# A three-pass graph kernel: where the second pass places the last stages of the first, and two of its eight row slots

**Trace summary.** One profiled execution on the slowest core, in us unless ns is written; L12 is line 12 of the kernel. 1 busy time (PEld: TensorE's weight loads), 2 busy tenths in 40 slices (PEclk: granted clock), 3 DMA queues, 4 the chain that ended last, 5 costly groups with the idle time before them and its releaser, 6 DMA issues.

```text
span 994.1 us, 11330 instructions
## 1 busy us (share of the span) xinstructions
PE 931.9 (94%) x3457; PEld 629.1 (63%) x3457; DVE 725.9 (73%) x859; ACT 564.5 (57%) x626; POOL 289.9 (29%) x356
## 2 busy tenths in 40 slices
PE   7899999999997888899999589999999999999995
PEld 2355555555554664566666467777878787878783
DVE  3579888888886643777776786797679875987760
ACT  4675585585574442666665346943595349543432
POOL 1125225225314122666665730120112011201011
PEclk9899999999998999999999799999999999999998
DMA  9997777776702549799999999989777987798600
GB/s 310 364 379 227 248 244 226 240 252 216 222 0 85 183 166 346 225 367 364 357 361 211 211 199 215 201 180 215 146 160 159 217 175 142 159 209 168 141 12 15
DMA packets 233065, 211.66 MB, mean 213 GB/s; under 512 B 7384, under 2 KB 171244, under 8 KB 233020
## 3 DMA queue, kind: packets, MB, share of 16 engines
q1 hardware_dynamic: 224048, 205.55, 78.5%
q10 hardware_dynamic: 8492, 4.21, 1.6%
q0 software_dynamic: 480, 1.38, 0.4%
HBM read 206.91 MB, written 4.19 MB: 212 GB/s over the span
## 4 chain that ended last, share of the span: by engine, by line
PE 45%; issue 18%; POOL 17%; DVE 7%; ACT 4%; SPq 4%; DMA 3%; POOLq 0%; ACTq 0%; DVEq 0%
PE ps L1334 11%; PE ps L1329 11%; PE ps L1328 11%; PE ps L1358 4%; DVE ml L1209 3%; POOL ln L720 3%; POOL ln L723 3%; POOL t L745 3%; POOL ln L725 2%; DMA ring<-in_adj_dram 2%; PE ps L632 2%; SPq L456 2%; POOL ln L721 2%; PE ps L1365 1%; PE ps L1268 1%
## 5 line engine op out<-in xcount | busy, mean ns | idle before, releaser
L632 PE MATMUL ps<-ring,xs 128*128 128x512 f32 x512 | 233.0, 606 | 10.8 <-DMA ring<-in_adj_dram 10.8
L1431 ACT ACTIVATE mh<-ring 128x2048 fp32r<-128x2048 f32 x64 | 122.8, 1918 | 145.0 <-PE ps L1334 129.3
L1531 DVE STREAM_TRANSPOSE ring<-ring 128x2048 f32<-128x2048 f32 x64 | 147.7, 2307 | 46.7 <-ACT ring L1440 35.7
L1538 DVE TENSOR_TENSOR ml<-ring,mh 128x2048 fp32r<-128x2048 f32 x64 | 147.5, 2305 | 40.6 <-ACT mh L1431 40.6
L632 PEld LDWEIGHTS ps<-ring,xs 128*128 128x128 f32 x512 | 96.8, 194 | 122.9 <-issue 103.6
L1209 DVE TENSOR_TENSOR ml<-ring,mh 128x1024 fp32r<-128x1024 f32 x96 | 121.2, 1308 | 57.6 <-ACT mh L1064 56.8
L720 POOL TENSOR_TENSOR ln<-mv,lnc 128x4 f32<-128x4 f32 x32 | 32.1, 1003 | 404.4 <-DVE mv L769 404.4
L887 DVE TENSOR_TENSOR acc<-acc,ring 128x2048 f32<-128x2048 f32 x48 | 135.5, 2823 | 17.2 <-DMA ring<-in_adj_dram 12.9
L1064 ACT ACTIVATE mh<-ring 128x1024 fp32r<-128x1024 f32 x96 | 98.7, 1057 | 37.8 <-PE ps L1259 26.6
L1328 PE MATMUL ps<-mh,x1h 128*128 128x512 f32 x256 | 109.9, 429 | 5.8 <-DVE x1l L1412 5.8
L1328 PE MATMUL ps<-mh,vh 128*128 128x512 f32 x256 | 101.4, 396 | 4.8 <-ACT mh L1431 4.8
(11 more groups left out here) (170 smaller groups left out, 1366.1 us busy)
## 6 DMA issues: line engine op xcount, KB each, us to landing
ring<-in_adj_dram SPq DMA_DIRECT2D x119, 1024.0 KB, 6.2
ring<-in_adj_dram SPq DMA_DIRECT2D x260, 256.0 KB, 5.3
xp<-in_x_dram SPq DMA_DIRECT2D x16, 256.0 KB, 7.3
xs<-in_x_dram SPq DMA_DIRECT2D x8, 256.0 KB, 9.0
x_rows<-z ACTq DMA_DIRECT2D x8, 256.0 KB, 6.2
self<-in_L_gnn_x_dram SPq DMA_DIRECT2D x16, 128.0 KB, 3.7
ring<-x_rows SPq DMA_DIRECT2D x8, 256.0 KB, 6.3
xp<-x_rows SPq DMA_DIRECT2D x8, 256.0 KB, 6.6
```

Source lines behind the costliest of these rows:

```text
L632: last = pe.matmul(ps[:, par, :], xs[:, k, :], ring[:, q, b * PANEL:(b + 1) * PANEL], start=(k == 0), stop=(every_edge and k == CHUNKS - 1 ...
L1431: act.activation(pieces(mh, q), turned_slot(q), ACT.Copy).then_inc(hi3, 1)
L1531: dve.transpose(turned_slot(q).rearrange("p (t g c) -> p g t c", t=BLK, c=SQ), ring[:, q % ROW_SLOTS, :].rearrange("p (g t c) -> p g t c", ...
L1538: dve.tensor_tensor(pieces(ml, q), turned_slot(q), pieces(mh, q).bitcast(FP32), ALU.subtract).then_inc(lo3, 1)
```

**Timings so far.**

| what | us |
|---|---|
| time, median of 3 (lowest, highest) | 995.02 (994.47, 997.28) |
| the profiled execution's own time | 996.03 |
| its span in the profile | 994.1 |
| TensorE busy in the span | 931.9 |
| VectorE / ScalarE / GpSimd busy | 725.9 / 564.5 / 289.9 |
| mean granted TensorE clock (1 is 2.4 GHz) | 0.976 |
| TensorE busy on stages of panels 6 and 7 from 304 to 388 us: second layer / first layer (two lines) / hT / sums / own rows | 7.2 / 2.4 + 2.4 / 2.3 / 1.0 / 0.6 |
| TensorE idle for a load from 300 to 420 us | 1.9 |

**Task.**

```python
A = M / (jnp.sum(M, axis=0, keepdims=True) + EPS)
mask = A > THRESH
W = jnp.where(mask, A, 0.0)
T = h @ W_in + b_in
weighted_sum = jnp.einsum('ji,jd->id', W, T)
...
agg = agg @ W_out + b_out
out = agg + (h @ W_self + b_self)
...                                   # layer norm, gamma, beta
h = _layer(node_features, mobility_matrix, W_in1, ...)   # pass 1 (128 -> 256)
h = jax.nn.relu(h)
h = _layer(h, mobility_matrix, W_in2, ...)               # pass 2 (256 -> 128)
...
x = _layernorm(x + _L0_gnn_ref(x, adj, ...))
# pass 3: ax = a @ x for x and for x2, three small layers each, a merge, and a layer norm
```

**Modification.**

`ORDER2` puts slot 6 of panel 0 behind slot 5, and slots (0,7), (1,6) behind (1,5); slot (1,7) comes inside panel 2. `LOADS2` follows. The stages of panels 6 and 7 move, mostly to later halves of panels 0 and 1. VectorE computes the layer norm factors of panel 7, by a shift seed and three Newton steps, in place of GpSimd. In pass 1 three stages move one slot earlier in the steady panels. The first layer norms of pass 2 are placed anew for panels 2 to 5. The buffer `accf` moves to the second group of tiles.

```diff
-FIRST_PAIR = tuple((0, q) for q in range(SPLIT)) + tuple((1, q) for q in range(SPLIT)) + \
-    tuple((p, q) for p in range(2) for q in range(SPLIT, SLOTS))
-ORDER2 = FIRST_PAIR + tuple((p, q) for p in range(2, PANELS) for q in range(SLOTS))
-LOADS2 = tuple((1, q) for q in range(SPLIT)) + ((2, 0), (2, 1), (2, 2), (2, 3), (1, 6), (2, 4), (1, 7), (2, 5), (2, 6),
-                                                (2, 7)) + tuple((p, q) for p in range(3, PANELS) for q in range(SLOTS))
+ORDER2 = tuple((0, q) for q in range(7)) + tuple((1, q) for q in range(6)) + ((0, 7), (1, 6)) + \
+    tuple((2, q) for q in range(4)) + ((1, 7),) + tuple((2, q) for q in range(4, 8)) + \
+    tuple((p, q) for p in range(3, PANELS) for q in range(SLOTS))
+LOADS2 = tuple((1, q) for q in range(7)) + tuple((2, q) for q in range(6)) + ((1, 7), (2, 6), (3, 0), (3, 1), (3, 2), (2, 7)) \
+    + tuple((3, q) for q in range(3, 8)) + tuple((p, q) for p in range(4, PANELS) for q in range(SLOTS))
...
 pe_pass1:
-                    if post and q == 3:
+                    if post and q == (3 if second_panel else 2):
                         stage_own(p - 1, 1 - par)
-                    if post and q == 5:
+                    if post and q == (5 if second_panel else 4):
                         stage_layer1(p - 1)
...
 (the same for copies on ScalarE, 4 -> 3, and layer1 on VectorE, 6 -> 5)
...
+        def dve_factors(dve, steps, out_sem, moments, f):
+
+            v, hv, t, y, nm = f[:, 0, :], f[:, 1, :], f[:, 2, :], f[:, 3, :], f[:, 4, :]
+            steps.did(dve.tensor_scalar(v, moments[:, :, 1], LN_EPS, None, ALU.add))
+            steps.settle()
+            steps.did(dve.tensor_scalar(y.bitcast(I32), v.bitcast(I32), -0.5, RSQRT_SEED, ALU.mult, ALU.add))
+            steps.did(dve.tensor_scalar(hv, v, -0.5, None, ALU.mult))
+            steps.settle()
+            for _ in range(3):
+                steps.did(dve.tensor_tensor(t, y, y, ALU.mult))
+                steps.settle()
+                steps.did(dve.tensor_tensor(t, t, hv, ALU.mult))
+                steps.settle()
+                steps.did(dve.scalar_tensor_tensor(y, t, 1.5, y, ALU.add, ALU.mult))
+                steps.settle()
+            dve.scalar_tensor_tensor(nm, moments[:, :, 0], -1.0, y, ALU.mult, ALU.mult).then_inc(out_sem, 1)
...
 act_pass2 (h = 2 * q + half; before: after slot n of the old order, n = 0, 1, 3, 9, 10, 15):
+                    if (p, h) == (0, 3):
+                        normalise1(PANELS - 2)
+                    if (p, h) == (0, 6):
+                        relus1(PANELS - 2)
+                    if (p, h) == (0, 10):
+                        copies1(PANELS - 1, 1)
+                    if (p, h) == (1, 7):
+                        normalise1(PANELS - 1)
+                    if (p, h) == (1, 9):
+                        relus1(PANELS - 1)
+                    if (p, h) == (2, 2):
+                        copy_y(0)
...
 pool_pass2:
-            pool_factors1(pool, S1, steps1, PANELS - 1)
...
 dve_pass2 (before: n = 0, 3, 5, 12):
+                    if (p, h) == (0, 2):
...
+                        edge1(PANELS - 1, 1)
+                    if (p, h) == (0, 9):
+                        layer2(PANELS - 2, 0)
+                    if (p, h) == (1, 1):
+                        layer1(PANELS - 1, 1)
+                        dve.wait_ge(S1.stats_ready, PANELS)
+                        dve_factors(dve, steps, S1.factors, mv, ln)
+                    if (p, h) == (1, 11):
+                        layer2(PANELS - 1, 1)
...
 pe_pass2 (before: n = 1, 2, 3, 4, 10, 11, 15):
+                    if (p, h) == (0, 3):
+                        stage_hT(PANELS - 2)
+                    if (p, h) == (0, 7):
+                        stage_layer2(PANELS - 2)
+                        stage_own(PANELS - 1, 1)
+                    if (p, h) == (0, 10):
+                        stage_layer1(PANELS - 1)
+                    if (p, h) == (1, 7):
+                        stage_hT(PANELS - 1)
+                    if (p, h) == (1, 9):
+                        stage_layer2(PANELS - 1)
```

More of the change, by code:

```diff
@@ L55 @@
 NODES2 = (7, 0, 1, 2, 3, 5, 4, 6)
-FIRST_PAIR = tuple((0, q) for q in range(SPLIT)) + tuple((1, q) for q in range(SPLIT)) + \
-    tuple((p, q) for p in range(2) for q in range(SPLIT, SLOTS))
-ORDER2 = FIRST_PAIR + tuple((p, q) for p in range(2, PANELS) for q in range(SLOTS))
-LOADS2 = tuple((1, q) for q in range(SPLIT)) + ((2, 0), (2, 1), (2, 2), (2, 3), (1, 6), (2, 4), (1, 7), (2, 5), (2, 6),
-                                                (2, 7)) + tuple((p, q) for p in range(3, PANELS) for q in range(SLOTS))
+ORDER2 = tuple((0, q) for q in range(7)) + tuple((1, q) for q in range(6)) + ((0, 7), (1, 6)) + \
[3 more added lines that the diff above has]
+    + tuple((3, q) for q in range(3, 8)) + tuple((p, q) for p in range(4, PANELS) for q in range(SLOTS))
+WHOLE_AT = {pq: n + 1 for n, pq in enumerate(pq for pq in ORDER2 if pq[1] >= SPLIT)}
 ROW_SLOTS = 4
@@ L221, in gnn_program @@
         acc = sb("acc", [P, SLOTW], where=first)
-        accf = sb("accf", [P, PANEL], where=first)
         junk_a = sb("junk_a", [P, SLOTW], I8, where=first)
@@ L231, in gnn_program @@
         t1 = sb("t1", [P, BLK, H], where=second)
+        accf = sb("accf", [P, PANEL], where=second)
         hT = sb("hT", [P, 2, PANEL], where=second)
@@ L712, in panel @@
                         relus(p - 2)
-                    if post and q == 4:
+                    if post and q == (4 if second_panel else 3):
                         copies(p - 1, 1 - par)
@@ L908, in panel @@
                         layer2(p - 2, par)
-                    if post and q == 6:
+                    if post and q == (6 if second_panel else 5):
                         layer1(p - 1, 1 - par)
@@ L1016, in ring_free @@
             if q >= SPLIT:
-                eng.wait_ge(whole2, p * WHOLE + (q - SPLIT) + 1)
+                eng.wait_ge(whole2, WHOLE_AT[p, q])
             else:
@@ L1030, in copy_y @@
             def copy_y(r):
-                act.wait_ge(whole2, (r + 1) * WHOLE)
+                act.wait_ge(whole2, WHOLE_AT[r, SLOTS - 1])
                 if r >= 1:
@@ L1066, in act_pass2 @@
                     h = 2 * q + half
-                    if p >= 3 and h == 1:
-                        norm_a(p - 2)
[L1069 to L1073, removed]
-                        norm_b(p - 2)
[L1075 to L1086, removed]
+                    if (p, h) == (0, 3):
[10 more added lines that the diff above has]
+                        copy_y(0)
+                    if (p, h) == (2, 9):
+                        norm_a(0)
+                    if (p, h) == (2, 11):
+                        copy_y(1)
+                    if (p, h) == (3, 1):
+                        norm_b(0)
+                    if p >= 3 and h == 3:
+                        copy_y(p - 1)
+                    if (p, h) in ((3, 6), (4, 4), (5, 3)) or p >= 6 and h == 1:
+                        norm_a(p - 2)
+                    if (p, h) == (4, 1):
+                        norm_b(1)
+                    if (p, h) == (5, 0):
+                        norm_b(2)
+                    if p >= 5 and h == 11:
+                        norm_b(p - 2)
         def pool_factors2a(pool, steps, r):
@@ L1212, in dve_pass2 @@
                     h = 2 * q + half
-                    if p == 2 and h == 1:
+                    if (p, h) == (0, 2):
+                        dve.wait_ge(S1.sums_out, PANELS)
+                        if detect:
+                            dve_save_sums(dve, steps1, PANELS - 1)
+                        edge1(PANELS - 1, 1)
[7 more added lines that the diff above has]
+                        layer2(PANELS - 1, 1)
+                    if (p, h) == (2, 2):
                         layer(0)
-                    if p >= 3 and h == 5:
+                    if (p, h) == (2, 11):
+                        residual(0)
+                        layer(1)
+                    if (p, h) in ((3, 9), (4, 8), (5, 6)) or p >= 6 and h == 5:
                         residual(p - 2)
-                    if p == 2 and h == 7:
-                        residual(0)
-                    if p >= 2 and h == (9 if p == 2 else 7):
+                    if (p, h) in ((3, 9), (4, 9), (5, 8)) or p >= 6 and h == 7:
                         layer(p - 1)
[L1221 to L1231, removed]
             return steps
@@ L1270, in whole_slot @@
                 last.then_inc(whole2, 1)
-            for n, (p, q) in enumerate(ORDER2):
-                if p == 0 and q == 0:
-                    pe.wait_ge(S1.v_done, SPLIT)
+            pe.wait_ge(S1.v_done, SPLIT)
+            for p, q in ORDER2:
                 if q >= SPLIT:
                     whole_slot(p, q)
+                    if (p, q) == (1, SPLIT):
+                        pe_turn_y(pe, 0)
                 for half in range(2 if q < SPLIT else 0):
                     split_half(p, q, half)
```

(7 more changed lines are left out.)

**Predicted.** TensorE was taken as the bound, except where it waits for its feeders in pass 2's first three panels. Of about 27 us lost there, 21 would return and 6 stay: 995 - 21 = 974 us, range 965 to 987.

**Outcome.** Change in run time: -2.2%.

The changed kernel took 973.68 us (median of 4 runs, 972.9 to 974.5), the kernel before 995.36 us beside it (994.47 to 997.28). The ratio is 0.9776, with a 95% interval of 0.976 to 0.9793: 21.7 us faster.

The account below looks back on a forecast made before the run.

Parts of the forecast that it names:

- The main cause: First three panels of pass 2: TensorE waits for the engines feeding it, 14.0 us for high and 5.1 us for low parts.
- The sum: Whole kernel: about 21 of 27 us lost would be regained, 995 - 21 = 974 us.
- the recoverable loss: First three panels of pass 2: 117.0 us against 89 to 90 us without waits, about 27 us lost.
- remaining hand-overs and panels 3 to 5: Pass 2: 6 of the 27 us were left as not regained.
- about 15 us of stage work: First three panels of pass 2: stages of panels 6 and 7 add about 15 us of TensorE work to 74.4 us.
- the early use of float32 slots: Pass 2: whole slot 6 consumed early, its buffer reloaded while TensorE works, so the late pair's 1.9 us load wait goes.
- VectorE's factors: Panel 7's chain: VectorE's small steps replace about 10 us of GpSimd and cost VectorE about 3 us where it has room.
- The stages of pass 1: Pass 1: the move brings panel 6's factors forward and costs nothing, as TensorE is full there.
- The rival for a slower time: Panel 1's longer VectorE run and late slot 7 starve TensorE, clock low, loads delayed: about 1,000 us; slower had chance 0.04.

**Why the prediction was right.**

**The main cause.** TensorE is the bound, and in the first three panels of pass 2 it stood still for 19.8 of 117.0 us and ran part of the rest at the lower clock. ScalarE and VectorE work in order. They stood at stages whose inputs were not ready and could not make TensorE's next operands. TensorE's waits for high parts were 9.3 us behind stages of panels 6 and 7 and 3.5 us behind pass 2's own norm step in panel 2. The change moves each such stage to where its input is ready or operands are in hand, and puts float32 slots where they cover VectorE's long stages and free their buffers early. The three panels fell from 117.0 to 88.7 us, with TensorE's waits for high parts in them from 12.8 us to none. With the stages of panels 6 and 7 alone put back the kernel was 1.27% slower than the changed one (12.6 us), with the order of slots and loads alone put back 0.98% (9.8 us). With both put back it took 1.0011 times the kernel before, so without these two nothing is gained in net. That does not make the rest idle: in that kernel the new places of pass 2's own norm steps still shortened panel 2 from 33.1 to 24.7 us, and cost 11.2 us in the three panels behind it.

**The sum (995 - 21 = 974 us; 973.68 measured).** The prediction put the recoverable loss at 27 us, from three panels of 24.8 us and about 15 us of stage work against 117.0 us, took 21 of it and left 6 for remaining hand-overs and panels 3 to 5. Both terms were too small. In the changed kernel the same three panels took 86.1 us without their listed waits (88.7 - 2.6), so the loss before was about 30.9 us. The stage work is nearer to 12.8 us than to 15 by its start times in the trace after, and each later panel of 24.8 us holds a wait of 0.5 us of its own. What stayed lost was 9.5 us: 2.6 us of waits in the three panels, 5.8 us given back in panels 3 to 5, and 1.1 us after the last slot. The first error is 3.9 us, the second 3.5 us, and they cancel; the main mechanism and the size of the gain were right, but the hit to within a microsecond is luck.

**Why panels 3 to 5 gave time back.** VectorE did the residual and the next panel's norm step between two low parts (405.5 to 409.7 us, 4.3 us), and TensorE waited 2.9 us for the next low part. With only the second step moved to the last half of these panels, TensorE's waits from 391.8 to 480 us fell from 6.7 to 1.7 us and the ratio from 0.9776 to 0.9718, about 4 us in the profiled spans. So this loss was a placement, not a limit of loads or of GpSimd.

**Loads were under-sized.** The prediction counted the early use of float32 slots as one wait of 1.9 us. Put back alone, the order cost about 9.8 us: 3.0 us of waits for two loads, 2.4 us for a low part that the float32 slot had covered, and about 4 us in panels 3 and 4, in part at the lower clock. The missing term was the slot's use as cover: for 3.4 us TensorE needs nothing from ScalarE and VectorE.

**VectorE's factors were over-rated.** The prediction counted about 10 us less in panel 7's chain as part of the gain. The chain did get shorter (2.4 us in place of 9.0 us), but with GpSimd doing it the kernel took 0.9758 of the time before, the same as with VectorE. At its new place ScalarE comes to the normalise step 7.6 us after the statistics are ready, so only 1.4 us of the slower chain showed, and none of that on TensorE. With the old order and the old places the factors on VectorE even lengthened a wait: TensorE stood 3.8 us for a low part where it had stood 1.3 us in the kernel before.

**The stages of pass 1.** The prediction said that their move brings panel 6's factors forward and costs nothing. Both held, but it brings nothing either: with them put back the ratio was 0.978.

**The rival for a slower time**, that VectorE's longer run in panel 1 and the late slot 7 starve TensorE, did not happen in the changed kernel: from 320 to 400 us TensorE was busy throughout, at a granted clock of 1.00. The mechanism itself is real. It showed once the float32 slot was taken from between (2.4 us) and once the stages stood at their old places (slot (0,7) waited 1.9 us for panel 7's v).

**Open.** Of the 28.3 us that the three panels became shorter, 17.2 us are listed waits (19.8 to 2.6). The other 11.1 us are the same work, 97.2 us before and 86.1 us after; about 8 us of it is the granted clock (0.93 to 1.00), by the estimate from the two windows, and about 3 us is not accounted for. What the new places of the norm steps in panels 2 to 5 are worth in the changed kernel was not tested. The 1.1 us given back after the last slot was not traced; it is no more than the spread between executions of one kernel (972.9 to 974.5 us).

**What to carry to other kernels.**

Where engines run in order and one bounds the kernel, place each side stage by two numbers: when its input is ready, and how many operands the bounding engine then has in hand: a stage that stands before its input is ready stops its engine, as ScalarE stood 6.0 us at one norm step in the kernel before. Use work that needs no feeder (here float32 slots) as cover right where a feeder has its longest stage, and where it frees a buffer. After such a change look at the panels behind it: two steps of one feeder back to back, 4.3 us between two operands, took back a fifth of what the first three panels had gained, and one of them moved by two or three halves returned about 4 of the 5.8 us.

**What the runs showed of the hardware.**

**The same wait, with the clock kept and with the clock halved.** The changed kernel and the one that differs from it only in computing panel 7's factors on GpSimd have the same 2.9 us wait of TensorE in panel 3, after the same full stretch. In the changed kernel the clock stayed; in the other's profiled execution it fell to half. The window from 410 to 415 us, in the changed kernel and then in the other:

```profile
410.00:415.00 5.00, 3.90 (x13) 2.56 (x14) 4.45 (x4) 1.59 (x4) 4.76 (x6) 1.00 0.92 298
```

```profile
410.00:415.00 5.00, 4.00 (x9) 3.14 (x10) 4.36 (x4) 1.65 (x4) 4.76 (x6) 0.50 0.95 298
```

The float32 pair behind it took 8.17 us in place of 7.03 us, and that execution took 976.82 us where the kernel's three others took 973.53 to 974.12 us. Two more kernels have this wait of 2.9 us: with the stages of pass 1 put back the clock stayed at 1.00 and the pair took 7.03 us, with the stages of panels 6 and 7 put back it fell to 0.50 and the pair took 8.21 us. So behind such a wait the clock falls in some executions and not in others, and a fall can cost about 3 us more than the wait itself. That the clock made the difference is read from these traces, not tested.

**GpSimd's small steps are longer beside VectorE's subtractions.** In the kernel with GpSimd's factors, GpSimd's steps on 128x4 elements and VectorE's timeline of the same stretch:

```profile
338.13 1.02 POOL L724 TENSOR_TENSOR ln<-ln,lnc 128x4 f32<-128x4 f32 x1
339.23 0.20 POOL L726 TENSOR_TENSOR ln<-ln 128x4 f32<-128x4 f32 x1
339.50 1.23 POOL L728 TENSOR_TENSOR ln<-ln 128x4 f32<-128x4 f32 x1
340.82 1.23 POOL L730 TENSOR_TENSOR ln<-ln,lnc 128x4 f32<-128x4 f32 x1
342.13 0.20 POOL L732 TENSOR_TENSOR ln<-ln,lnc 128x4 f32<-128x4 f32 x1
342.41 1.13 POOL L734 TENSOR_TENSOR ln<-ln 128x4 f32<-128x4 f32 x1
```

```profile
339.45 2.54 DVE L1235 TENSOR_TENSOR ml<-ring,mh 128x1024 fp32r<-128x1024 f32 x2 [1.46 <-ACT mh L1082]
342.26 2.53 DVE L1235 TENSOR_TENSOR ml<-ring,mh 128x1024 fp32r<-128x1024 f32 x2 [0.27 <-ACT mh L1082]
```

The first row is the step that raises to a power: it took 1.02 us with VectorE idle, so that length is its own. The others multiply or add. Such a step takes 0.20 us when it starts in VectorE's idle time (before 339.45, and between 341.99 and 342.26 us) and 1.1 to 1.2 us when it falls beside a subtraction (1.27 us, half of 2.54), and it ends as the subtraction ends (340.73 and 340.72 us, for one). The Trainium skill, page "SBUF — State Buffer", section "SBUF: two separate sides", states that a VectorE operation with two SBUF inputs and a GpSimd operation that reads SBUF share a port pair under "an exclusive lock, not a bandwidth split", held for the whole instruction. By that rule a step waits out one subtraction, and the rows of the multiplying and adding steps agree with it. GpSimd's chain of nine steps took 9.0 us here. Six of the nine took 1.1 to 1.2 us in place of 0.20 us, so an estimate from these rows is that over 5 us of it are waiting for VectorE; that is read from the trace and was not tried by an experiment.
